# Where a mixture of experts adds its second bias: by a product while routing, or as a row with each expert tile

**Profiler page.** The page is one execution under the profiler, slowest core; times in us unless marked ns, Lnnn a source line. Parts: engine busy times, 40 slices in busy tenths (PEclk is TensorE's granted clock), DMA queues, the critical chain, the costliest instruction groups (busy, mean ns, idle before and its releaser), DMA issues. The chain is left out here.

```text
span 2583.2 us, 45035 instructions
## 1 busy us (share of the span) xinstructions
PE 2132.5 (83%) x13794; PEld 1129.0 (44%) x13794; DVE 1802.1 (70%) x5178; ACT 1333.5 (52%) x2917; POOL 892.4 (35%) x1586
## 2 busy tenths in 40 slices
PE   2899999999994455999749999999999999556655
PEld 1355455555543345999612333333333333134444
DVE  3778788888846552122158888898888887289995
ACT  0466566666671012444305777777777677523333
POOL 5333333333205772000154344443444420144341
PEclk9899999999995557999858999999999999878888
DMA  5222222222201113445322222222222221000000
GB/s 163 69 82 66 75 64 88 64 88 64 89 13 39 45 47 113 142 141 144 93 66 73 79 73 61 65 71 74 78 63 65 60 70 31 1 9 13 13 17 17
DMA packets 154205, 173.60 MB, mean 67 GB/s; under 512 B 38440, under 2 KB 122096, under 8 KB 153840
## 3 DMA queue, kind: packets, MB, share of 16 engines
q1 hardware_dynamic: 144320, 153.33, 19.7%
q0 software_dynamic: 8192, 16.79, 2.2%
q10 hardware_dynamic: 1456, 0.60, 0.1%
HBM read 119.78 MB, written 49.28 MB: 65 GB/s over the span
## 5 line engine op out<-in xcount | busy, mean ns | idle before, releaser
L608 ACT ACTIVATE l_probs<-bank 128x512 f32<-128x512 f32 (+3 forms) x2048 | 974.1, 521 | 481.0 <-PE bank L518 243.6
L505 PE MATMUL bank<-k_stack,q_stack 96*128 96x512 bf16 (+3 forms) x2048 | 712.5, 353 | 84.9 <-DMA k_stack<-scratch 53.7
L704 DVE TENSOR_REDUCE l_rowmax<-bank 128x1 f32<-128x512 f32 x1024 | 639.3, 683 | 101.2 <-PE bank L505 101.0
L518 PE MATMUL bank<-q_stack,k_stack 128*128 128x512 bf16 (+3 forms) x2048 | 693.0, 345 | 18.9 <-ACT l_probs L608 18.8
L701 DVE CUSTOM_DVE_ANT_0 bank<-bank,mask_rows_q 128x512 f32<-128x512 f32 (+3 forms) x1024 | 478.3, 519 | 145.2 <-PE bank L505 139.2
L534 PE MATMUL bank<-l_probs,v_aug 128*32 128x512 f32 (+3 forms) x4096 | 464.4, 525 | 19.4 <-ACT l_oT L642 16.8
L518 PEld LDWEIGHTS bank<-q_stack,k_stack 128*128 128x128 bf16 x2048 | 199.2, 98 | 466.6 <-ACT l_probs L608 308.1
L459 POOL CAST l_rowmax_parts<-l_rowmax 128x16 bf16<-128x16 f32 x128 | 25.3, 197 | 894.0 <-DVE l_rowmax L704 459.2
L505 PEld LDWEIGHTS bank<-k_stack,q_stack 96*128 96x128 bf16 x2048 | 201.6, 99 | 297.7 <-DVE l_rowmax L704 87.0
L521 PE MATMUL bank<-mask_rows_k,ident_bf 128*128 128x128 bf16 x1024 | 218.1, 219 | 0.0
L1565 PE MATMUL bank<-w_in_T,fp_xqT 128*128 128x352 f32 x256 | 117.4, 620 | 100.0 <-DVE fp_h L1651 99.3
(11 more groups left out here) (228 smaller groups left out, 2582.2 us busy)
## 6 DMA issues: line engine op xcount, KB each, us to landing
q_stack<-scratch SPq DMA_DIRECT2D x384, 96.0 KB
k_stack<-scratch SPq DMA_DIRECT2D x384, 96.0 KB
experts_w<-in_w SPq DMA_DIRECT2D x72, 256.0 KB, 2.5
scratch<-l_q_parts SPq DMA_DIRECT2D x32, 384.0 KB, 2.7
scratch<-l_k_parts SPq DMA_DIRECT2D x32, 384.0 KB, 3.3
experts_rows<-rows_in SPq DMA_DIRECT2D x72, 128.0 KB, 2.1
rows_out<-experts_y SPq DMA_DIRECT2D x72, 128.0 KB, 2.1
q_stack<-l_rowmaxT SPq DMA_DIRECT2D x384, 4.0 KB, 2.3
```

The source lines that it names most:

```text
L505: nc.tensor.matmul(bank[:, 0:keys(t)], q_stack[n % 2][0:MAXROW, h, t * P:(t + 1) * P], k_stack[n % 2][0:MAXROW, h, 0:keys(t)], start=True, ...
L518: last = nc.tensor.matmul(bank[:, first(t):S], k_stack[n % 2][:, h, t * P:(t + 1) * P], q_stack[n % 2][:, h, first(t):S], start=True, stop ...
L608: nc.scalar.activation(probs[:, u % PSLOTS, c0:S], st_bank[bank_of(u)[0]][:, c0:S], ACT.Exp, scale=SCALE).then_inc(exp_done, 1)
L704: nc.vector.tensor_reduce(rowmax[:, g % 2, c:c + 1], scores, X_AXIS, ALU.max).then_inc(max_done, 1)
```

**Timings so far.**

| what | value |
|---|---|
| median of 3 runs | 2584.2 us (2581.73 to 2589.02) |
| profiled execution, its own time | 2584.93 us |
| its span | 2583.2 us |
| mean granted TensorE clock | 0.902 of full speed |
| PE / DVE / ACT / POOL busy | 2132.5 / 1802.1 / 1333.5 / 892.4 us |
| last scatter of `route` starts | 989.92 us |
| first load of `experts` starts | 995.34 us |
| L1483, copy of an expert output, VectorE | 72 times, 425 ns each, 212.6 us idle before it in all |
| L1449, expert output, TensorE | 1152 products, 140.1 us busy |

**Computes.**

```python
gate_probs = softmax(LN(x) @ Wg + bg)
topk_probs, topk_idx = top_k(gate_probs, 2)
topk_probs = topk_probs / sum(topk_probs)
weights = einsum('bske,bsk->bse', onehot, topk_probs)
h = gelu(einsum('bsd,edf->bsef', LN(x), W1) + b1)
y = einsum('bsef,efd->bsed', h, W2) + b2      # b2: 8 x 128
x = x + einsum('bsed,bse->bsd', y, weights)
```

**Change tried.** The weights-by-b2 product, its transposes, its copies and its two additions leave `route`; so does the resident copy of b2. In `experts` SyncE loads the row of b2 of the tile's expert, repeated over the 128 partitions, into one of four buffers, after a wait for the output that used this buffer last. VectorE adds it where it copied before. The two shares of a token sum to 1, so the same bias reaches x through the gather.

```diff
@@ load_constants, ScalarE
-            for name in ("wqk0", "wv0", "wp0", "bqk0", "wqk1", "wv1", "w_gate_e", "b2"):
+            for name in ("wqk0", "wv0", "wp0", "bqk0", "wqk1", "wv1", "w_gate_e"):
@@ route
-    GS = 15
+    GS = 13
...
@@ route, TensorE
-            def bias(b, n):
-                pe.wait_ge(step, value(GS * (b + 1)))
-                if n >= 1:
-                    pe.wait_ge(wT_ready, value(b))
-                for t in range(ST):
-                    last = nc.tensor.transpose(wT_bank[...], weights[:, t, :], ident[:, :])
-                last.then_inc(wT_mm, 1)
-                pe.wait_ge(wT_ready, value(b + 1))
-                if n >= 1:
-                    pe.wait_ge(bias_added, value(b))
-                for t in range(ST):
-                    last = nc.tensor.matmul(bias_bank[...], weightsT[...], m["b2"][:, :],
-                                            start=True, stop=True)
-                last.then_inc(bias_mm, 1)
...
@@ route, ScalarE
-                act.wait_ge(wT_mm, value(i + 1))
-                if n >= 1:
-                    act.wait_ge(bias_mm, value(i))
-                for k in range(STEP):
-                    last = nc.scalar.copy(weightsT[:, k, :], wT_bank[k][0:NE, :])
-                last.then_inc(wT_ready, 1)
@@ route, VectorE
-                nc.vector.tensor_tensor(shared[:, :, :, :], selected[:, :, :, :],
-                                        share[:, :, :].unsqueeze(3).broadcast_to([P, ST, 2, NE]), ALU.mult).then_inc(step, 1)
...
-                nc.vector.tensor_tensor(weights[:, :, :], shared[:, :, 0, :], shared[:, :, 1, :], ALU.add).then_inc(step, 1)
...
-            def add_bias(b, n):
-                dve.wait_ge(bias_mm, value(b + 1))
-                for k in range(STEP):
-                    half = x[:, at(b), k * S:(k + 1) * S]
-                    last = nc.vector.tensor_tensor(half, half, bias_bank[k][:, :], ALU.add)
-                last.then_inc(bias_added, 1)
@@ experts, SyncE, load
                 sp.dma_start(b1[k][:, :], dram["b1_by_expert"][:, e, :]).then_inc(loaded[k], 16)
+                if n >= LANES:
+                    sp.wait_ge(y_ready, value(j - LANES + 1))
+                sp.dma_start(b2[k][:, :], dram["b2_on_all"][:, e, :]).then_inc(b2_loaded[k], 16)
@@ experts, VectorE
-                    nc.vector.tensor_copy(y[n % LANES][:, :], y_bank[n % 2][:, 0:TILE]).then_inc(y_ready, 1)
+                    dve.wait_ge(b2_loaded[n % LANES], value(uses(j, n, 16)))
+                    parts = lambda a: a.rearrange("p (s e) -> p s e", s=SUB)
+                    nc.vector.tensor_tensor(parts(y[n % LANES][:, :]), parts(y_bank[n % 2][:, 0:TILE]),
+                                            b2[n % LANES][:, :].unsqueeze(1).broadcast_to([P, SUB, E]), ALU.add).then_inc(y_ready, 1)
@@ build
+        row = dram["b2"]
+        dram["b2_on_all"] = bass.AP(row.tensor, row.offset, [[0, P], [E, NE], [1, E]])
```

More of the change, by code:

```diff
@@ L930, in route @@
     ident = m["ident"]
-    xT_bank, gate_bank, wT_bank, bias_bank, rank_bank = psum[0:2], psum[2], psum[3:5], psum[5:7], psum[7]
+    xT_bank, gate_bank, turn_bank, rank_bank = psum[0:2], psum[2], psum[3:5], psum[7]
     region = routed_rows(NB)
@@ L949, in route @@
         selected = sb("selected", [P, ST, 2, NE])
-        shared = sb("shared", [P, ST, 2, NE])
-        weights = sb("weights", [P, ST, NE])
-        weightsT = sb("weightsT", [NE, STEP, S])
         either = sb("either", [P, ST, NE], BF16)
@@ L973, in route @@
         rank_mm, slot_ready, scattered = sem("rank_mm"), sem("slot_ready"), [sem("scattered0"), sem("scattered1")]
-        wT_mm, wT_ready, bias_mm, bias_added = sem("wT_mm"), sem("wT_ready"), sem("bias_mm"), sem("bias_added")
         count_mm, table, filled = sem("count_mm"), sem("table"), sem("filled")
@@ L980, in route @@
         weights4, turns = fp4_weights(dram), fp4_turns(m)
-        turn_banks = [*xT_bank, *wT_bank]
+        turn_banks = [*xT_bank, *turn_bank]
         block = ctx.enter_context(nc.Block())
@@ L1079, in rank @@
                                  start=False, stop=True, skip_group_check=True).then_inc(rank_mm, 1)
-            def bias(b, n):
-                pe.wait_ge(step, value(GS * (b + 1)))
-                if n >= 1:
-                    pe.wait_ge(wT_ready, value(b))
-                for t in range(ST):
-                    last = nc.tensor.transpose(wT_bank[t // TT][0:NE, t % TT * P:(t % TT + 1) * P], weights[:, t, :], ident[:, :])
-                last.then_inc(wT_mm, 1)
-                pe.wait_ge(wT_ready, value(b + 1))
-                if n >= 1:
-                    pe.wait_ge(bias_added, value(b))
-                for t in range(ST):
-                    last = nc.tensor.matmul(bias_bank[t // TT][:, t % TT * P:(t % TT + 1) * P],
-                                            weightsT[:, t // TT, t % TT * P:(t % TT + 1) * P], m["b2"][:, :],
-                                            start=True, stop=True)
-                last.then_inc(bias_mm, 1)
             def body(i, n):
@@ L1103, in body @@
                     gate(i + 1, n + 1)
-                bias(i, n)
             steps(pe, body)
@@ L1109, in _ @@
             pe.wait_ge(xnT_ready, STEPS)
-            pe.wait_ge(wT_ready, STEPS)
             for k, (slot_, c, cols, rows, _) in enumerate(turns):
@@ L1235, in shares @@
                 dve.wait_ge(step, value(base + 13))
-                nc.vector.tensor_tensor(shared[:, :, :, :], selected[:, :, :, :],
-                                        share[:, :, :].unsqueeze(3).broadcast_to([P, ST, 2, NE]), ALU.mult).then_inc(step, 1)
                 nc.vector.tensor_copy(m["shares"][:, at(b), :], share[:, :, :].rearrange("p t k -> p (t k)"))
-                dve.wait_ge(step, value(base + 14))
-                if n >= 1:
-                    dve.wait_ge(wT_mm, value(b))
-                nc.vector.tensor_tensor(weights[:, :, :], shared[:, :, 0, :], shared[:, :, 1, :], ALU.add).then_inc(step, 1)
             def quantise_weights(k):
@@ L1277, in body @@
                     statistics(i + 2, n + 2)
-                if n > 0:
-                    add_bias(i - 1, n - 1)
                 for k in {0: range(0, 3), 1: range(3, 6), STEPS - 2: range(6, 7)}.get(n, ()):
@@ L1282, in _ @@
             steps(dve, body)
-            add_bias(STEPS - 1, STEPS - 1)
             t0 = STEPS
@@ L1359, in experts @@
         b1 = [sb(f"b1_{k}", [P, FC]) for k in range(LANES)]
+        b2 = [sb(f"b2_{k}", [P, E]) for k in range(LANES)]
         rowsT = [sb(f"rowsT{k}", [P, TILE]) for k in range(2)]
@@ L1363, in experts @@
         loaded = [sem(f"loaded{k}") for k in range(LANES)]
+        b2_loaded = [sem(f"b2_loaded{k}") for k in range(LANES)]
         stored = [sem(f"stored{k}") for k in range(LANES)]
@@ L1708, in build @@
             "w_gate_e": mem.sb("w_gate_e", [P, 8]), "bg": mem.sb("bg", [P, 8]),
-            "b2": mem.sb("b2", [8, E]),
             "w_in_T": mem.sb("w_in_T", [P, 2, HID]), "w_down_T": mem.sb("w_down_T", [P, len(CHUNKS), E]),
```

**Effect.** Run time went up by 0.97%.

| | before | after |
|---|---|---|
| median of ten runs | 2584.23 us (2579.13 to 2590.96) | 2612.01 us (2599.38 to 2620.02) |
| profiled execution, its own time | 2584.93 us | 2615.24 us |
| its span | 2583.2 us | 2613.5 us |
| first to last addition or copy of an expert output starts | 262.8 us | 286.3 us |

The ratio is 1.0097, with a 95% interval of 1.0075 to 1.0120: the change makes the kernel slower by about 25 us, clear of the measurement's spread. 2590 us was predicted, and the range ended at 2603 us.

What follows compares the result with a forecast made beforehand. SyncE's load round in the expert stage was to become the bound, 3.84 us against TensorE's 3.73 us. With 0 us from routing, 57 tiles by 0.11 us add 6 us: 2590 us predicted, range 2581 to 2603 us.

Steps and rivals of the forecast that it cites:

- Nothing is gained in the routing stage, since GpSimd sets its pace.: Routing stage: GpSimd sets the pace and none of the removed work stands ahead of a scatter, so 0 us.
- two and two: Routing stage: the change was read as removing two products and two additions on VectorE from each of eight steps.
- SyncE becomes the bound, at a round of 3.84 us.: Expert stage: a fourth load and a wait make SyncE's round 3.84 us, 0.11 us over TensorE's 3.73 us.
- Copy and addition cost the same on VectorE.: Expert stage: VectorE's copy and addition count as equal, with 2.95 us of idle time before each.
- 57 tiles by 0.11 us give 6 us.: Expert stage: after the first 15 tiles, each of 57 tiles loses 0.11 us to SyncE's longer round, 6 us in all.
- The lead of the loads: Expert stage: loads run about 1.6 us early, which was to absorb the longer round for the first 15 tiles.
- The new issue might cost 0.75 us, for a round of 4.0 us and 2602 us.: Expert stage, slower case: wait and issue of b2 together cost 0.75 us, giving a 4.0 us round and about 2602 us.
- the high end: Whole kernel: upper end of the predicted range, 2603 us.
- a free 0.5 us: Expert stage: SyncE's wait for y, 0.59 us on average, less about 0.05 us for one start after another.

**Why the prediction was right about the place and wrong about the size.**

The main cause of the 25 us is SyncE, which issues the expert stage's DMAs: with a fourth load per tile its round no longer fits into TensorE's 3.73 us, its 36.6 us of waiting over 62 tiles are used up, and the stage runs at SyncE's mean round of 4.09 us. 66 rounds took 269.9 us instead of 246.3 us. Three quarters of that, 17.8 us, are rounds longer than the regular 3.82 us, most of them in step with fetches of instructions, about one in four tiles, which cost the kernel before nothing. With a table read of about the same length in place of the load, and no DMA added, the kernel took 2611.17 us (ratio 1.0107, 1.0075 to 1.0139), the whole loss. With the load of b2 in place and the load of b1 left out after the first four tiles, as many issues as before, it took 2591.09 us (ratio 1.0016, 0.9998 to 1.0034).

Point by point:

- **Nothing is gained in the routing stage, since GpSimd sets its pace.** Right. With this half alone the kernel took 2585.6 us (ratio 0.9999, 0.9982 to 1.0016). VectorE's wait for GpSimd grew from 31.8 us to 47.9 us in six waits. Two readings were slightly off without bearing on this: the change takes one product and three additions from VectorE in each step, not two and two, and GpSimd did wait for slots once, 6.3 us at the first step.
- **SyncE becomes the bound, at a round of 3.84 us.** Right for the regular round: it was 3.82 us. 5.8 us of the 23.6 us between the sums of 66 rounds come from it, near the 6 us that were predicted. That the two agree so well is partly luck: it was 0.09 us in 66 rounds, not 0.11 us in 57.
- **Copy and addition cost the same on VectorE.** Right: 425 ns each.
- **57 tiles by 0.11 us give 6 us.** This step failed. It took the regular round as the mean round. 22 of the 66 rounds were longer than 4.1 us, 15 of them because about every fourth tile one of SyncE's issues takes 0.85 to 1.84 us instead of 0.35 us. What the rounds took beyond 3.82 us adds up to 17.8 us, a term that the sum did not have. The lead of the loads did not last 15 tiles either: once the stage was filled TensorE waited for a load for the first time until 1028.87 us, for the b1 of SyncE's eighth tile, which landed 3.99 us after its issue at 1024.84 us instead of 2.5 us.
- **The new issue might cost 0.75 us, for a round of 4.0 us and 2602 us.** The issue of b2 did not cost that; the mean round still reached 4.09 us, by the long rounds, and so the time lay beyond the high end.

Could the rows of before have told? In part. SyncE's issues there were at most 0.78 us long, three of them over 0.5 us in the whole stretch, so issues of 1 us and more came with the change and stood in no row. But a sum by medians of an engine with a free 0.5 us is a sum for the case that nothing ever delays it. That SyncE would have no time left to catch up could be seen.

What the long issues coincide with, the traces show. Each page of the profile lists a queue of instructions, q8; its packets have 16,384 bytes. By their starts and lengths in the traces 16 of them fall into the expert stage of each of the eight kernels, behind its first five tiles, about one in four tiles, and they take 0.88 to 1.66 us. In that stretch the eight kernels have 54 issues of 0.75 us or more, and all 54 overlap such a packet: after the change, the issue of 1.38 us at 1057.99 us overlaps one that begins at 1057.83 us and takes 1.25 us. After the change the 16 rounds with a packet take 4.74 us on average and the other 50 take 3.88 us; with the table read it is 4.75 and 3.87 us; before the change it is 3.73 us for both. So the packets were there before, and what changed is what they meet. Before, each met the store of y, which landed after 2.8 to 3.9 us instead of 2.1 us and kept nobody waiting. After, they meet SyncE's loads, and SyncE has no time left to make up for it. With b2's load cut to 16 rows they make loads land late more than they lengthen issues: 15 of TensorE's 17 waits for a load, 16.7 of 17.4 us, end within 4.2 us of a packet's start. With 22 waits that are met already in place of the load it is 14 of 17, 21.1 of 22.4 us.

Why a packet holds up a DMA is open, and no run moved the packets by themselves, so this part of the cause rests on the coincidence. Some issues that overlap a packet take their usual time. The runs leave out some other causes. The long issues do not need the data of b2, since they come with the table read alone (14 issues over 0.5 us, with a regular round of 3.8 us). They do not need a SyncE without room, since they come when b1's load is left out (12). They are not counted in SyncE's instructions, since a dozen instructions more per tile left 2 of them. In the kernel before there were 3, in the one with the routing half alone none over 0.5 us. The Trainium skill says in "Perfetto Trace Analysis", section "DMA Instruction — HWDGE (DVE, Sync)", that the profiled length of such an instruction holds a wait for a lock, the making of the descriptors and a semaphore push, not the movement of the data. That agrees with long issues that appear without added data; which of these parts grows, no run here shows.

A second queue did not make the load free. With b2 loaded through ScalarE's queue the kernel took 2593.06 us (ratio 1.0032, 1.0010 to 1.0054): b1's load landed after 3.3 us instead of 2.5 us, and TensorE waited 11.1 us for such loads. Whether the data alone cost anything on SyncE's queue is not shown: without b1's later loads the interval holds 1, and without b2's data the loss was as large as with them.

**What to carry to other kernels.**

Before adding a small DMA to a loop, sum the issuing engine's round from start to start, as for any other engine, and compare it with its waiting time: here 0.52 us of issue met 0.5 us of room, and 64 KB of data hardly mattered. When an engine loses its last free time, take its mean round and not its regular one, since every hiccup that it used to catch up on, or that used to hit something nobody waited for, now reaches the end: 5.8 us were foreseeable from medians, 17.8 us came from the longer rounds. Instruction fetches are one such hiccup, so see in the trace what they fall on before and after a change. And work that is taken off an engine which waits for another gives nothing back, however many instructions it was.

**What the runs showed of the hardware.**

- A hardware DMA with an address from a register costs SyncE 0.52 us from start to start (0.33 to 0.35 us of it the issue); the round was 3.82 us whether the load moved 64 KB or 8 KB; reading one table entry into a register costs about as much.
- An issue of SyncE that takes 0.35 us as a rule took around 1 us and up to 1.84 us about every fourth tile of 3.8 us in some kernels and hardly ever in others, at nearly the same DMA load. All 54 issues of 0.75 us or more overlap a 16,384-byte instruction packet of 0.88 to 1.66 us. Why is open.
- Such a packet also made DMAs land late: all 16 stores of y that it met in the kernel before landed after 2.8 to 3.9 us instead of 2.1 us.
- Loads of one size landed later when a second engine's queue was in use: 2.5 us became 3.2 us for 256 KB, with the same bytes in all as on one queue.
- 22 waits whose conditions had long been met, which ran as about a dozen instructions at 0.06 us each, in place of the load, made SyncE's round 4.03 us instead of 3.82 us: waits that are met already are not free on this engine.
